# Attention with its keys turned round by 64: band slabs 256 wide, and banded and bandless key tiles taken in turn

## What was changed

The keys of a batch, and V with them, are stored turned round by 64 places: key k lies at column (k + 64) mod 1024. The band of query tile L then begins at column 128 L and is 200 long, so it lies in two key tiles, and that of the last tile goes on at column 0. The first 64 columns of the left copy of the keys take the last 64 keys of the right copy. The slab is 256 wide where it was 384. The order of the key tiles is changed, so that tiles with bands and without them come in turn. VectorE adds the band in one or two strips, GpSimd's correction covers columns 128 to 199 of the slab where it covered 8 columns, and the store of the right keys has three more transfers.

```diff
--- before.py
+++ after.py
@@ -1604,7 +1604,7 @@
 PITCH = BAND + P
 ROW = GROUP * PITCH + 8
 STRIP = 32
-SLAB = 3 * P
+SLAB, SHIFT = 2 * P, LEFT
 
 
 class AttentionWeights:
@@ -1638,9 +1638,10 @@
...
     HALF, MAX = 64, 48
     QUERY, KEY, LEFT_KEY, RIGHT_KEY = ((0, 0, 0), (1, 1), (2,)), ((0, 1, 2), (0, 1), (0,)), 1, 2
-    LOADS, DISTANCE_LOADS, SAVES = 4, 6, (6, 3, 3)
+    LOADS, DISTANCE_LOADS, SAVES = 4, 6, (6, 3, 6)
 
     def __init__(self, nc, room, batches, tokens):
         self.Q = room.sb("Q", [P, 2, 2, tokens], BF16)
@@ -1651,15 +1652,17 @@
 
     def write_parts(self, queue, b, j, parts, done):
 
-        rows = self.parts[b, j].rearrange("q p w -> p q w")
-        at = 0
+        rows, left = (self.parts[b, k].rearrange("q p w -> p q w") for k in (j, self.LEFT_KEY))
+        at, last = 0, self.parts.shape[4] - SHIFT
         for group in (self.QUERY if j == 0 else self.KEY):
             n = len(group)
             if j == 0:
                 for k in range(n):
                     queue.dma_start(rows[:, at + k, :], parts[:, group[0], :]).then_inc(done, 16)
             else:
-                queue.dma_start(rows[:, at:at + n, :], parts[:, 0:n, :]).then_inc(done, 16)
+                queue.dma_start(rows[:, at:at + n, SHIFT:], parts[:, 0:n, 0:last]).then_inc(done, 16)
+                if j == self.RIGHT_KEY:
+                    queue.dma_start(left[:, at:at + n, 0:SHIFT], parts[:, 0:n, last:]).then_inc(done, 16)
             at += n
 
     def load(self, queue, j, y, h, done):
@@ -1667,8 +1670,9 @@
         b, head = y // 4, y % 4 * 4 + h
         dst = (self.Q, self.KL, self.KR)[j]
         row = self.HALF * (h % 2)
-        queue.dma_start(dst[row:row + 6 * HD, y % dst.shape[1], h // 2, :],
-                        self.parts[b, j, :, head * HD:(head + 1) * HD, :]).then_inc(done, 16)
+        first = P if j == self.RIGHT_KEY else 0
+        queue.dma_start(dst[row:row + 6 * HD, y % dst.shape[1], h // 2, first:],
+                        self.parts[b, j, :, head * HD:(head + 1) * HD, first:]).then_inc(done, 16)
 
     def load_distance(self, queue, done):
         for hh in range(2):
@@ -1700,7 +1704,7 @@
 
 def attention_inputs(nc, XT, ident, ident16, weights, wqk, kb, stacks, V, Vg, slab, nm, skew, skew_bufs, scratch):
 
-    NTOK, HALVES, W = XT.shape[1], 2, 512
+    NTOK, HALVES, W, KT = XT.shape[1], 2, 512, 8
     SC = 1.0 / float(HD) ** 0.5
     with Room(nc, "ai") as room:
         sb, sem = room.sb, room.sem
@@ -1749,8 +1753,8 @@
                 for k in range(4):
                     step(take.step(pool, k))
                 pool.memset(Vg[:, :, :, :, :], 0.0).then_inc(const, 1)
-                pool.memset(slab[:, :, :, 0:LEFT], 0.0).then_inc(const, 1)
-                pool.memset(slab[:, :, :, LEFT + BAND:], 0.0).then_inc(const, 1)
+                pool.memset(slab[:, 0, :, 0:LEFT], 0.0).then_inc(const, 1)
+                pool.memset(slab[:, :, :, P + LEFT:], 0.0).then_inc(const, 1)
                 pool.wait_ge(const, 2)
                 pool.memset(Vg[:, :, :, :, HD:HD + 1], 1.0).then_inc(const, 1)
                 pool.wait_ge(const, 5)
@@ -1782,8 +1786,15 @@
                     if g >= 4:
                         pe.wait_ge(v_ok, g - 3)
                     for t in range(4):
-                        last = pe.matmul(G[:, 4 + g % 4, t * P:(t + 1) * P], XT[:, (4 * g + t) * P:(4 * g + t + 1) * P],
-                                         wv[:, :], start=True, stop=True)
+                        out, tok = G[:, 4 + g % 4, t * P:(t + 1) * P], (4 * g + t) * P
+                        if (4 * g + t) % KT:
+                            last = pe.matmul(out, XT[:, tok - SHIFT:tok - SHIFT + P], wv[:, :], start=True, stop=True)
+                        else:
+                            far = tok + KT * P - SHIFT
+                            pe.matmul(out[0:SHIFT, :], XT[:, far:far + SHIFT], wv[:, :], start=True, stop=True,
+                                      skip_group_check=True)
+                            last = pe.matmul(out[SHIFT:P, :], XT[:, tok:tok + SHIFT], wv[:, :], start=True, stop=True,
+                                             skip_group_check=True)
                     last.then_inc(vproj, 1)
 
             @block.vector
@@ -1891,12 +1902,29 @@
     span = range(beats.FIRST, beats.last)
 
     def tile_order(x):
-        return (0, 1, 2, 3, 4, 5, 6, 7) if x % 2 == 0 else (3, 4, 5, 6, 7, 0, 1, 2)
+
+        return (0, 1, 5, 2, 6, 3, 7, 4) if x % 2 == 0 else (4, 5, 1, 6, 2, 7, 3, 0)
+
+    def banded(x, step):
+
+        near = [(qt, (tile_order(x)[step // 4] - (x % 2 * LT + qt)) % KT) for qt in range(LT)]
+        return [(qt, d) for qt, d in near if d <= 1]
 
     def last_banded(n):
 
         x, qt = n // 4, n % 4
-        return ("T", x, 4 * min(qt + 1 + x % 2, 4) + 3)
+        return ("T", x, max(step for step in range(32) if qt in dict(banded(x, step))))
+
+    def valid(n):
+
+        return (LEFT if n % KT == 0 else 0), (P + LEFT if n % KT == KT - 1 else BAND)
+
+    def strips(L):
+
+        lo, hi = valid(L)
+        if L < KT - 1:
+            return [(L * P + lo, L * P + hi, lo)]
+        return [(L * P, L * P + P, 0), (0, LEFT, P)]
 
     with Room(nc, "at") as room:
         sb, sem = room.sb, room.sem
@@ -1955,8 +1983,9 @@
 
                 def fix(n):
                     pool.wait_ge(band_in[n % 4], 16 * (n // 4 + 1))
-                    at = slab[:, n % NSLAB, :, 2 * P:2 * P + RIGHT]
-                    pool.tensor_tensor(at, at, qe[:, n % NQE, :, NPOS - 1:NPOS].broadcast_to([P, GROUP, RIGHT]),
+                    hi = valid(n)[1]
+                    at = slab[:, n % NSLAB, :, P:hi]
+                    pool.tensor_tensor(at, at, qe[:, n % NQE, :, NPOS - 1:NPOS].broadcast_to([P, GROUP, hi - P]),
                                        ALU.subtract).then_inc(s["slab_ok"], 1)
 
                 def gather(y):
@@ -2017,8 +2046,9 @@
                     if n >= NSLAB:
                         sp.wait_ge(s["t_ok"], t_place[last_banded(n - NSLAB)] + 1)
                     skewed = buf[0:P * (ROW - 1)].rearrange("(p w) -> p w", p=P)[:, 0:GROUP * PITCH]
-                    sp.dma_start(slab[:, n % NSLAB, :, LEFT:LEFT + BAND],
-                                 skewed.rearrange("p (h w) -> p h w", h=GROUP)[:, :, 0:BAND]
+                    lo, hi = valid(n)
+                    sp.dma_start(slab[:, n % NSLAB, :, lo:hi],
+                                 skewed.rearrange("p (h w) -> p h w", h=GROUP)[:, :, lo:hi]
                                  ).then_inc(band_in[n % 4], 16)
                     piece = beats.taken_apart(n)
                     if piece is not None and piece[2] == 4:
@@ -2063,13 +2093,10 @@
                     return both
 
                 def add_band(x, step):
-                    kt = tile_order(x)[step // 4]
-                    for qt in range(LT):
-                        d = kt - (x % 2 * LT + qt) + 1
-                        if 0 <= d <= 2:
-                            at = slab[:, (4 * x + qt) % NSLAB, step % 4, d * P:(d + 1) * P]
-                            last = pe.matmul(T[:, t_place["T", x, step] % 3, qt * P:(qt + 1) * P], at, ident[:, :],
-                                             is_transpose=True, start=False, stop=True, skip_group_check=True)
+                    for qt, d in banded(x, step):
+                        at = slab[:, (4 * x + qt) % NSLAB, step % 4, d * P:(d + 1) * P]
+                        last = pe.matmul(T[:, t_place["T", x, step] % 3, qt * P:(qt + 1) * P], at, ident[:, :],
+                                         is_transpose=True, start=False, stop=True, skip_group_check=True)
                     return last
 
                 for t in span:
@@ -2108,7 +2135,7 @@
                             pe.wait_ge(s["t_done"], m - 1)
                         both = turned(x, step)
                         for k in range(2):
-                            if step < 20:
+                            if banded(x, step):
                                 add_band(x, step + k).then_inc(s["t_ok"], 1)
                             else:
                                 both[k].then_inc(s["t_ok"], 1)
@@ -2209,13 +2236,14 @@
                         qt, half, h = i // 4, i // 2 % 2, 2 * (1 - i % 2)
                         q = 4 * x + qt
                         L = x % 2 * LT + qt
-                        lo, hi = max(L * P - LEFT, half * W), min(L * P + P + RIGHT, half * W + W)
                         dve.wait_ge(s["s_ok"], n + 1)
-                        if lo < hi:
-                            dve.wait_ge(s["slab_ok"], q + 1)
-                            at = S[:, n % 2, :, lo - half * W:hi - half * W]
-                            bands(dve.tensor_tensor(at, at, slab[:, q % NSLAB, h:h + 2, lo - (L - 1) * P:hi - (L - 1) * P],
-                                                    ALU.add))
+                        for first, end, place in strips(L):
```

(6 more changed lines are left out.)

## What the kernel has to compute

```
LEFT, RIGHT, HEAD = 64, 8, 8
q, k, v = proj(Wq, bq), proj(Wk, bk), proj(Wv, bv)          # b h l d
attn = einsum('bhld,bhrd->bhlr', q, k) * scale
dist = clip(arange(L)[None, :] - arange(L)[:, None], -LEFT, RIGHT) + LEFT
rel = einsum('bhld,lrd->bhlr', q, dist_emb[dist]) * scale
attn = softmax(attn + rel)
out = einsum('bhlr,bhrd->bhld', attn, v) @ Wo.T + bo
```

## The kernel as it stood

| | |
|---|---|
| median of 3 runs | 2402.04 us (2400.44 to 2402.22) |
| profiled execution, its own time | 2397.72 us |
| span of its trace | 2396.0 us |
| TensorE matmuls busy | 1851.9 us (77%) |
| VectorE busy | 1696.0 us (71%) |
| ScalarE busy | 1288.3 us (54%) |
| GpSimd busy | 1085.2 us (45%) |

### Its profile

One profiled execution on the slowest core, in us unless ns is written; L12 is line 12 of the kernel. 1 busy time (PEld: TensorE's weight loads), 2 busy tenths in 40 slices (PEclk: granted clock), 3 DMA queues, 4 the chain that ended last, 5 costly groups with the idle time before them and its releaser, 6 DMA issues. The chain is left out here.

```text
span 2396.0 us, 39260 instructions
## 1 busy us (share of the span) xinstructions
PE 1851.9 (77%) x12452; PEld 1084.8 (45%) x12452; DVE 1696.0 (71%) x2332; ACT 1288.3 (54%) x2501; POOL 1085.2 (45%) x1397
## 2 busy tenths in 40 slices
PE   3788888865317999237999899998989988666995
PEld 2466666664204666222333333333333333544774
DVE  3477777786616999659888888888888884442443
ACT  3688888883202333214666666666666666311442
POOL 2488888884274777133332333233322220355442
PEclk9788989986558999668999999999999999678997
DMA  5233333334111111255555455545554441211224
GB/s 205 80 98 96 94 94 94 94 97 170 37 52 33 43 43 42 85 179 161 157 157 157 130 157 157 157 131 157 157 158 137 139 127 33 73 34 51 59 59 133
DMA packets 253057, 258.36 MB, mean 108 GB/s; under 512 B 21913, under 2 KB 201946, under 8 KB 252602
## 3 DMA queue, kind: packets, MB, share of 16 engines
q1 hardware_dynamic: 244218, 238.03, 33.2%
q0 software_dynamic: 8640, 17.84, 2.2%
HBM read 151.76 MB, written 104.04 MB: 107 GB/s over the span
## 5 line engine op out<-in xcount | busy, mean ns | idle before, releaser
L2157 ACT ACTIVATE at_prob<-at_T 128x512 f32<-128x512 f32 x1024 | 555.5, 595 | 317.1 <-PE at_T L2071 224.6
L2219 DVE TENSOR_REDUCE at_part<-at_S 128x2 f32<-128x1024 f32 x512 | 616.3, 1221 | 11.1
L381 POOL TENSOR_TENSOR all_XN<-mb_h,mb_Crep 128x1024 f32<-128x1024 f32 x128 | 301.3, 2366 | 70.7 <-DVE mb_h L578 65.8
L2143 PE MATMUL at_AC<-at_prob,a_Vg 128*32 128x512 f32 x2048 | 272.7, 604 | 0.3 <-ACT at_prob L2157 0.2
L2071 PE MATMUL at_T<-all_ident,a_slab 128*128 128x128 f32 x1408 | 224.6, 286 | 0.0
L2217 DVE TENSOR_TENSOR at_S<-at_S,a_slab 128x400 f32<-128x400 f32 (+4 forms) x320 | 153.1, 478 | 81.7 <-PE at_S L2045 62.5
L2071 PEld LDWEIGHTS at_T<-all_ident,a_slab 128*128 128x128 f32 x1408 | 148.8, 141 | 79.9 <-issue 79.9
L1959 POOL TENSOR_TENSOR a_slab<-a_slab,at_qe 128x32 f32<-128x32 f32 x128 | 31.3, 245 | 328.4 <-DMA a_slab<-skew 324.5
L474 ACT ACTIVATE mb_ub<-mb_uT,mb_BT 128x256 f32<-128x256 f32 x352 | 149.2, 496 | 38.6 <-DVE mb_uT L542 38.6
L2045 PE MATMUL at_S<-a_KL,a_Q 64*128 64x512 bf16 (+3 forms) x768 | 130.8, 337 | 48.0 <-DVE at_Qm L2192 24.2
L703 PE MATMUL mb_Y<-all_ident,all_XN 128*128 128x128 f32 x1024 | 146.5, 296 | 25.5 <-POOL all_XN L381 25.5
(11 more groups left out here) (282 smaller groups left out, 3901.4 us busy)
## 6 DMA issues: line engine op xcount, KB each, us to landing
skew<-at_qe SPq DMA_DIRECT2D x128, 400.0 KB, 3.1
a_slab<-skew SPq DMA_DIRECT2D x128, 400.0 KB, 3.9
mb_Crep<-mamba_bc SPq DMA_DIRECT2D x128, 256.0 KB, 3.3
mb_Brep<-mamba_bc SPq DMA_DIRECT2D x40, 256.0 KB
ffn_rows<-all_zero SPq DMA_DIRECT2D x18, 520.0 KB, 5.6
e_xs<-ffn_rows SPq DMA_DIRECT2D x142, 65.0 KB, 1.8
a_Q<-qk_parts SPq DMA_DIRECT2D x64, 96.0 KB
a_KL<-qk_parts SPq DMA_DIRECT2D x64, 96.0 KB
```

The costliest lines, as they stand in the source:

```text
L381: pool.tensor_tensor(hc[:, t % NK, :, :], h[:, t % NH, :, :], Crep[:, t % NC:t % NC + 1, :].broadcast_to([P, C, W]), ALU.mult).then_inc(s[ ...
L2143: last = pe.matmul(AC[STRIP * h:STRIP * (h + 1), :], Vg[:, x // 2 % 2, kt, h, :], prob[:, (32 * x + 4 * p + h) % NPROB, :], start=(p == 0) ...
L2157: nc.scalar.activation(prob[:, g % NPROB, :], T[:, m % 3, :], ACT.Exp).then_inc(s["t_done"], 1)
L2219: dve.tensor_reduce(part[:, q % 2, half, h:h + 2], S[:, n % 2, :, :], AX, ALU.max, negate=True).then_inc(s["s_done"], 1)
```

## Timing with the edit

The edit saved 0.97% of the run time.

| | before | after |
|---|---|---|
| median | 2402.13 us (2400.44 to 2404.07, 4 runs) | 2377.8 us (2375.15 to 2382.97, 4 runs) |
| ratio | | 0.9903 (0.989 to 0.9916) |
| span of the trace | 2396.0 us | 2373.4 us |

What follows compares the result with a forecast made beforehand. TensorE and VectorE were taken to share the limit in the attention stage, with VectorE setting the pace after the change. Some 60% of 3.6 us idle a block, 2.2 x 32 = 70 us, gave 2402 - 70 = 2332 us, range 2300 to 2364.

Steps and rivals of the forecast that it cites:

- the forecast of 70: Whole attention stage: 2.2 us won in each of 32 blocks, 70 us in all, taking 2402 to 2332 us.
- That engine is mostly idle, so this costs nothing: GpSimd's correction of the slab: growing from 32 to 288 columns costs nothing, as the slab is ready beats ahead.
- some 0.2 us longer: GpSimd's correction in the attention stage: 288 columns take some 0.2 us more than its 245 ns for 32.
- VectorE's work does not change: VectorE in the attention stage: still 320 band additions with as many elements, busy 27.2 us of a 30.8 us block.
- one block of 30.8 us: Four query tiles and four heads, from one maxima addition at 1426.77 to the next at 1457.55 us.
- the forecast had 3.6: VectorE's idle time in a block: at most 3.6 us a block, 115 us in all, can be won.
- 60% of it, 2.2 us: Share of VectorE's idle time won per block; maxima, results and positions with two transposes still make it wait.
- 1.9 us a block: TensorE: 12 of 44 transposes removed a block, 160 ns each, falling from 27.6 to about 25.7 us.
- spreading the transposes over the beats: TensorE's transposes per head at a block's eight positions: 2, 3, 3, 2, 1, 0, 0, 0 become 1, 2, 0, 2, 0, 2, 0, 1.
- a lower clock for a less busy TensorE: Attention stage at clock 0.82: 34.5 us a block, ending at about 2520 us; slower by over 0.2% had chance 0.07.

## Afterwards

### Why the prediction was too large

- **Main cause.** The change removed 384 of 1408 band transposes from TensorE and spread the rest, so VectorE waited less for scores; but as it waited less, time that GpSimd's work takes from it began to count, and more of it was taken. GpSimd splits the next batch's queries and keys in instructions of 1.0 and 2.1 us. A minimum of 4 elements on VectorE that starts during one lasts until it ends (1.72 us in place of 0.16). With that splitting cut to 8 of 1024 columns the changed kernel took 2354.4 us in place of 2377.8, while the kernel before, cut in the same way, stayed at 2400.1 us (ratio 1.0005). (Cut so, both leave the scores of three of the four batches wrong.) So the change is worth 46.7 us without that splitting, and the splitting takes 22 to 23 us of it back, 18.4 us of them as busy time of VectorE. Both parts are seen: with the new keys and the key tiles in plain order the splitting took 6.0 us of VectorE's busy time, about as before the change (6.7), and cost 8 to 10 us where it had cost nothing; in the new order it took three times as much. Of the 46 us that are missing from the forecast of 70, this is one half; the other half, 23 us, is the gain that the forecast put too high (the block was mis-sized, below).

- **"That engine is mostly idle, so this costs nothing" is the step that failed.** So the prediction said of GpSimd, whose correction of a slab grew, and it had no term for what GpSimd blocks: it weighed the engine by its busy share and its deadlines. The wider correction was forecast some 0.2 us longer and is 0.42 us longer (245 to 667 ns in the mean). With the correction narrow again the kernel took 2369.3 us, so its width accounts for 7 to 8.5 us: minima on VectorE fell with it from 338 to 268 ns in the mean. Little of that is the correction's own blocking (3 minima, 1.3 us); the rest is that the splitting met VectorE's minima at other moments.

- **"VectorE's work does not change" held for its instructions and not for their duration.** Over 31 of the 32 blocks of the stage (a block is four heads and four query tiles) its busy time rose by 7.2 us, while the band additions stayed at 153 us in the whole kernel. It is the minima that grew, from 27.8 to 39.3 us: 21 of 124 lasted over 0.3 us, against 12 before.

- **The block was mis-sized.** The sum was built on one block of 30.8 us, and that is one of the eight in which TensorE makes a projection as well. The mean block took 29.36 us, of which VectorE was busy 25.7, so 3.65 us a block were idle; that the forecast had 3.6 is luck, as its block was too long and its idle share, from another stretch, too small. The term that failed is the share of this that could be won: "60% of it, 2.2 us" measured 1.53 us in the undisturbed blocks of the last batch, where GpSimd splits nothing (28.64 and 29.38 us in turn, to 27.21 and 27.75), 47 us over 31 blocks where 70 were forecast for 32. What remains is mostly waits for TensorE: VectorE was idle 81.6 us in 31 blocks even with the small splitting, and about 22 us of that stand before the reciprocal of a block's result; no run took these apart. Blocks with a projection gained only 1.2 us where nothing disturbed them.

- **The saving on TensorE was mis-sized too.** 12 transposes at 160 ns were to give 1.9 us a block. TensorE's busy time fell by 39.6 / 31 = 1.3 us. The transposes' own busy time fell from 224.6 us for 1408 to 184.4 us for 1024, which is 105 ns for each one removed, and a remaining one has 180 ns, so the mean over overlapping matmuls overstated what taking some away frees.

- **The order of the key tiles.** The forecast counted on spreading the transposes over the beats as well as on removing some. With the keys turned round but the tiles in plain order the kernel took 2380.0 us, no different within its interval. Both made their gain in undisturbed blocks (0.95 us a block by turning the keys round with the plain order, 0.6 by the new order), but what the order won went to the blocking: with the splitting small, plain order took 2369.9 us and the new one 2354.4.

- **The clock stayed.** The prediction's way to a slower kernel, a lower clock for a less busy TensorE, did not happen: the granted clock over the 31 blocks was 1.00 before and 0.99 after, with TensorE busy 88% of the time in place of 90%.

Left open: why nearly twice as many minima meet a long instruction of GpSimd since the change. The narrow correction brings the number back to 12, and plain order does as well, which points to the phase between the two engines; which of the shifts does it was not isolated.

### What to carry to other kernels

When two engines share the limit, relieving one can make small thefts from the other count that its waits had hidden. Before summing, list what else can stop the engine that will set the pace, waits and blocking alike, and look for instructions of it with a median near the minimum and a mean far above. And build the sum on the mean over many blocks, since a single one may hold extra work.

### What the runs showed of the hardware

In the changed kernel a VectorE minimum of 4 elements with both inputs in SBUF took up to 1.72 us beside a GpSimd subtraction of 1024 columns and ended with it, within 0.03 us. Casts and copies of GpSimd, with one input, held it up as well: 0.89 us beside a cast of 1024 columns that took 1.04. Its time counts as busy, so it doesn't show among the waits. The 23 maxima reductions that ran beside GpSimd's long subtractions, and read PSUM, took 1220 ns in the mean and 1225 at most, as the others did. GpSimd's correction took 245 ns for 32 elements a partition, 621 for 256 and 674 for 288, 1.7 ns an element. A removed fp32 transpose of 128 x 128 took 105 ns of TensorE's busy time with it, though one lasts 286 to 293 ns.
